# Second cross-attention: weighing V in two parts around the first half of K's projection

## The chip, the cores and the metric

The kernel runs on one core of one Trainium2 chip. The metric is device time in microseconds (us) of one execution. Five engines of the core work side by side, each through its own list of instructions in order: TensorE (PE, with its weight loads shown apart as PEld), VectorE (DVE), ScalarE (ACT), GpSimd (POOL) and SyncE (SP, which issues the transfers). They wait for one another through semaphores.

## The reference

Two layers over x (128 batches of 32 rows by 256) and a context of 128 x 257 x 256. Each layer has a cross-attention to the context, a self-attention and a feed-forward part, every one behind a layer norm and added back to x. The change is in the cross-attention of the second layer, which uses one matrix `Wq` for queries, keys and values, so that its V equals its K:

```python
def _L1_xattn_ref(q, k, v, Wq, Wo):
    Q = _split(q @ Wq.T, N_HEADS)          # 16 heads of 16 columns
    K = _split(k @ Wq.T, N_HEADS)
    V = _split(v @ Wq.T, N_HEADS)
    scores = einsum('bhqd,bhkd->bhqk', Q, K) / sqrt(d_k)
    attn = softmax(scores, axis=-1)
    out = einsum('bhqk,bhkd->bhqd', attn, V)
    return out.transpose(0, 2, 1, 3).reshape(b, s, h * dk) @ Wo.T

x = x + _L1_xattn_ref(_layernorm(x), ctx_1024, ctx_1024, L1_xattn_Wq, L1_xattn_Wo)
```

## The kernel before

The kernel runs six stages one after the other. Both cross-attentions are objects of one class, `CrossAttention`: the first has the tag `x0`, the second `x1`. The second is the one with `self.opening` set, and with `self.v_is_k` (V is a copy of K, turned by DVE and sent through DRAM). No scheduler orders the work: each engine has a method (`tensor`, `scalar`, `vector`, `gpsimd`, `sync`) whose loop over i writes its instructions out in order, and `wait_ge` calls hold them together.

One batch is one step of that loop. In the second cross-attention, step i of `tensor` does, in this order:

- `scores(i)`, L748: 8 matmuls, each with 32 rows of the array and 64 columns, into four banks `ps_score_x` (257 columns each).
- `weigh_v(i - 3)`, L759: the turned probabilities of batch i - 3 by its V. The context of 257 is cut into `SB` = 9 pieces of 32; for each piece 4 matmuls, one for each group of 32 columns of the array, add into one bank `ps_v_x`. That is 36 matmuls, of which each stands in the trace as two records. The last raises the semaphore `pv`.
- every eighth step `project_out`, L780, takes two of three rotating banks `ps_x` (named ps_0, ps_1 and ps_2 in the built program).
- `project_k(i + 2, m)` for m = 0 and m = 1, L242: K of batch i + 2, in two halves of 6 matmuls each, over the whole 128 x 128 array and 258 columns. Each half takes the next `ps_x` bank.
- every second step `turn_weighed`, L768, a transpose; in some steps more (the layer norm's transposes L372, Q's projection).

The others, in the same step: DVE takes the maxima of the scores (`find_max`, L941), turns K into V (`turn_v`, L957), in every second step divides and keeps the weighed V (`keep_weighed`, L969 and L974, which waits for `pv` of the batch weighed in this step), and turns the probabilities of the last step (`turn_prob`, L965). ACT splits the context (L848), takes the four exponentials (L869) and copies K out of its banks (L862). POOL makes the low part of the context (L1105). SP loads the context and sends V to DRAM and back into `v_wide` (L618, L637). `scores(i + 1)` waits for the last exponential of step i; `add_out` (L992, DVE) empties the banks of `project_out`.

Of the kernel before, what the change touches and what calls it, by code (L numbers as in the profile page):

```python
# [17 lines left out]
B, T, D = 128, 32, 256  # L18
# [7 lines left out]
SB = -(-S // 32)  # L26
# [203 lines left out]
def slot(b):  # L230

    return b % BPS // 8 * 8 + b % 2 * 4 + b % 8 // 2


def split_product(pe, out, lhs, rhs, pieces):

    steps = []
    for k in range(pieces):
        (lh, ll), (rh, rl) = lhs(k), rhs(k)
        steps += [(lh, rh), (lh, rl), (ll, rh)]  # L240
    for n, (a, b) in enumerate(steps):
        last = pe.do.matmul(out, a, b, start=n == 0, stop=n == len(steps) - 1)  # L242
    return last
# [303 lines left out]
class CrossAttention:  # L547
# [157 lines left out]
    def tensor(self, pe):  # L705
        s, tag, w, banks = self.s, self.tag, self.w, self.banks

        def project_q(n, m):
            bank, emptied = banks.take(("q", n, m), s.q, tag, n, m, 1)
            self.ln.await_turned(pe, n)  # L710
            if emptied:
                pe.wait_ge(*emptied)
            w["q"].await_split(pe)
            split_product(pe, bank[:, :], lambda k: w["q"].part(k, m * P, (m + 1) * P),
                          lambda k: self.xT.pair(lambda t: t[:, k, :]), KD).then_inc(*s.q_ps.at(tag, n, m))

        def project_k(b, m):
            bank, emptied = banks.take(("k", b, m), s.k, tag, b, m)
            pe.wait_ge(s.ctx_hi, tag, b)
            pe.wait_ge(s.ctx_lo, tag, b)  # L720
            pe.wait_ge(s.pad, tag)
            w["k"].await_split(pe)
            if emptied:
                pe.wait_ge(*emptied)
            split_product(pe, bank[:, 0:S_EVEN], lambda k: w["k"].part(k, m * P, (m + 1) * P),
                          lambda k: self.ctxT[b % 3].pair(lambda t: t[:, k, 0:S_EVEN]), KD).then_inc(*s.k_ps.at(tag, b, m))

        def project_v(b, j):
            bank, emptied = banks.take(("v", b, j), s.v, tag, b, j)
            pe.wait_ge(s.ctx_hi, tag, b)  # L730
            pe.wait_ge(s.ctx_lo, tag, b)
            pe.wait_ge(s.pad, tag)
            w["v"].await_split(pe)
            if emptied:
                pe.wait_ge(*emptied)
            split_product(pe, bank[:, 0:S_EVEN], lambda k: w["v"].part(k, j * P, (j + 1) * P),
                          lambda k: self.ctxT[b % 3].pair(lambda t: t[:, k, 0:S_EVEN]), KD).then_inc(*s.v_ps.at(b, j))

        def scores(b):
            pe.wait_ge(s.k, tag, b, KD - 1)  # L740
            pe.wait_ge(s.q, tag, b // BPS, KD - 1, 1)
            if b:
                pe.wait_ge(s.exp, tag, b - 1, HG - 1)
            for r in range(HG):
                rows = slice(r * T, (r + 1) * T)
                for m in range(KD):
                    q = self.q[b // BPS % 2][rows, m, slot(b), :, :].rearrange("p x q -> p (x q)")
                    ins = pe.do.matmul(self.ps[m * 2 * T:(m + 1) * 2 * T, r, 0:S], q, self.kT[b % 3][rows, m, 0:S],  # L748
                                       start=True, stop=True)
            ins.then_inc(*s.score.at(tag, b))  # L750

        def weigh_v(b):
            pe.wait_ge(s.v_placed[b % 4], tag, b, HG - 1)
            pe.wait_ge(s.prob_T, tag, b)
            if b >= 2:
                pe.wait_ge(s.weighed, tag, b // 2 - 1)
            for n in range(SB):
                for r in range(HG):
                    ins = pe.do.matmul(self.ps_v[r * T:(r + 1) * T, b % 2, :, :], self.probT[b % 3][:, r, n * T:(n + 1) * T],  # L759
                                       self.v_wide[b % 4][:, :, r, n, :], start=n == 0, stop=n == SB - 1)  # L760
            ins.then_inc(*s.pv.at(tag, b))

        def turn_weighed(p):
            bank, emptied = banks.take(("weighed", p), s.attn, tag, p)
            pe.wait_ge(s.weighed, tag, p)
            if emptied:
                pe.wait_ge(*emptied)
            pe.do.transpose(bank[:, 0:P], self.weighed[p % 2][:, :], self.consts["ident"][:, :]).then_inc(*s.weighed_T.at(tag, p))  # L768

        def project_out(a):  # L770
            out = [banks.take(("o", 2 * a + c), s.x_out, tag, 2 * a + c) for c in range(2)]
            pe.wait_ge(s.attn, tag, 4 * a + 3)
            pe.wait_ge(s.w_in[tag, "o"], 0)
            for bank, emptied in out:
                if emptied:
                    pe.wait_ge(*emptied)
            for r in range(HG):
                for c, (bank, _) in enumerate(out):
                    rows = slice(c * 2 * T, (c + 1) * 2 * T)
                    ins = pe.do.matmul(bank[:, 0:D], self.attn[a % 2][rows, r, :, :].rearrange("p k q -> p (k q)"),  # L780
                                       self.w_out[rows, r, :], start=r == 0, stop=r == HG - 1)
            ins.then_inc(*s.o_ps.at(tag, a))

        for b in range(2):
            if not self.v_is_k:
                for half in range(2):
                    project_v(b, half)
            for m in range(KD):
                project_k(b, m)
        pe.wait_ge(s.const_in, "o")  # L790
        for k in range(KD):
            self.ln.turn(pe, 0, k, banks)
        for m in range(KD):
            project_q(0, m)
        for i in range(B + self.lag + 4):
            n, j = i // BPS + 1, i % BPS
            if i < B:
                scores(i)
            if 0 <= i - self.lag < B:
                weigh_v(i - self.lag)  # L800
            a, rest = divmod(i - self.lag - 9, BPS // 2)
            if not rest and a >= 0 and self.opening:
                project_out(a)
            if self.opening and 0 <= i - B - 1 < 2:
                pe.wait_ge(s.exp, tag, B - 1, HG - 1)
                self.opening.project(pe, s, i - B - 1, self.ps[:, i - B - 1, :])
            if i + 2 < B:
                if not self.v_is_k:
                    for half in range(2):
                        project_v(i + 2, half)  # L810
                for m in range(KD):
                    project_k(i + 2, m)
            p, odd = divmod(i - self.lag - 2, 2)
            if not odd and 0 <= p < B // 2:
                turn_weighed(p)
            if self.opening and 0 <= i - B - 3 < 2:
                self.opening.project(pe, s, i - B - 1, self.ps[:, i - B - 1, :])
            if not rest and a >= 0 and not self.opening:
                project_out(a)
            if n < SG and j in (8, 9):  # L820
                self.ln.turn(pe, n, j - 8, banks)
            if self.opening and n == SG and j in (8, 9):
                self.opening.ln.turn(pe, 0, j - 8, banks)
            if self.ready and 0 <= i - (B - 2) < KD:
                self.ready.turn(pe, i - (B - 2), banks)
            if n < SG and j in (12, 13):
                project_q(n, j - 12)
# [1982 lines left out]
```

## Time and profile before

| | |
|---|---|
| median of three plain runs | 2430.67 us (2425.99 to 2437.09) |
| the profiled execution, whole / span of its instructions | 2427.36 / 2425.6 us |
| PE busy over the span | 2249.2 us (93%) |
| DVE, ACT, POOL busy | 1864.7 (77%), 1419.1 (59%), 881.0 us (36%) |
| the second cross-attention (first send of V to the last matmul of `weigh_v`) | 1325.3 to 1902.6 us |

The busy time of an engine is the union of its instructions. The end of a matmul is modelled, so that two matmuls that follow each other overlap in the trace: 0.28 us is shown for one whose successor starts 0.12 us later. Steps between starts are therefore what the text reckons with.

### The profile page before, as it was taken

To read this page: it belongs to the slowest core of one execution; us is meant where nothing else is said; L and a number is where in the kernel's file an instruction comes from. 1 tells how busy PE (TensorE), PEld (TensorE's weight loads), DVE (VectorE), ACT (ScalarE), POOL (GpSimd) and SP (SyncE) were. 2 spreads that over 40 slices of the span, in tenths; PEclk is the share of its full clock that TensorE was granted. 3 is DMA by queue.
4 is the path that set the end of the run, shared out by engine and by line. 5 is a ranking of instruction groups with operands and counts; after the bars stand their busy time and mean duration, and the time that the engine had idled before them with its cause. 6 is when DMAs were issued, how large, how long until landed. Compare 5 with 4: busy or idle time off the path is not lost. (4 is left out here: it accounts for less than half of the span.)

```text
span 2425.6 us, 103432 instructions
## 1 busy us (share of the span) xinstructions
PE 2249.2 (93%) x44156; PEld 1854.3 (76%) x44156; DVE 1864.7 (77%) x3749; ACT 1419.1 (59%) x3825; POOL 881.0 (36%) x769
## 2 busy tenths in 40 slices
PE   7999999999998984999997899999999899999997
PEld 6888888888874553888886677777777678888885
DVE  6777777778786786666665788888889778888886
ACT  5656656666554543555554676777777355555555
POOL 3233333333323121444443633444423543333330
PEclk9999999999999996999998999999999999999999
DMA  6455555555432227555554787778887522222220
GB/s 210 138 157 155 153 155 151 160 155 151 112 81 77 87 86 299 155 165 157 159 163 152 210 226 221 221 222 230 230 220 216 170 77 74 81 81 79 81 81 29
DMA packets 229672, 365.56 MB, mean 151 GB/s; under 512 B 34648, under 2 KB 113116, under 8 KB 227936
## 3 DMA queue, kind: packets, MB, share of 16 engines
q1 hardware_dynamic: 222400, 342.16, 46.9%
q0 software_dynamic: 6816, 16.79, 2.0%
q8 instruction: 351, 5.75, 1.1%
q14 instruction: 105, 0.86, 0.1%
HBM read 203.75 MB, written 78.77 MB: 116 GB/s over the span
## 5 line engine op out<-in xcount | busy, mean ns | idle before, releaser
L869 ACT ACTIVATE prob_x<-ps_score_x,neg_max_x 128x257 f32<-128x257 f32 x1024 | 402.5, 479 | 201.4 <-DVE neg_max_x L941 201.4
L941 DVE TENSOR_REDUCE neg_max_x<-ps_score_x 128x2 f32<-128x514 f32 x512 | 328.4, 682 | 110.9 <-PE ps_score_x L748 109.9
L759 PEld LDWEIGHTS ps_v_x<-v_wide_x,probT_x 128*32 128x32 f32 x18432 | 288.0, 109 | 128.3 <-issue 118.8
L759 PE MATMUL ps_v_x<-v_wide_x,probT_x 128*32 128x68 f32 x18432 | 335.8, 223 | 24.8 <-issue 15.8
L965 DVE STREAM_TRANSPOSE probT_x<-prob_x 128x1152 f32<-128x1152 f32 x256 | 343.9, 1343 | 0.0
L1105 POOL TENSOR_TENSOR ctxT_x_lo<-ready,ctxT_x_hi 128x514 fp32r<-128x514 f32 x128 | 153.0, 1196 | 367.3 <-ACT ctxT_x_hi L848 302.7
L1105 POOL TENSOR_TENSOR split<-loaded,split 128x514 fp32r<-128x514 f32 x128 | 153.3, 1198 | 333.1 <-ACT split L848 304.1
L2635 POOL TENSOR_TENSOR cells_s<-cells_s,moved_s 128x512 f32<-128x512 f32 x128 | 172.4, 1358 | 259.4 <-DMA moved_s<-w_s 187.8
L1221 ACT ACTIVATE loaded<-loaded,neg_max_s 128x32 f32<-128x32 f32 x512 | 156.6, 308 | 122.1 <-DVE neg_max_s L1210 122.1
L242 PE MATMUL ps_x<-split,w_q_x_hi 128*128 128x258 f32 x1024 | 208.0, 300 | 16.8 <-POOL split L1105 10.4
L860 ACT ACTIVATE kT_x<-ps_x,bias_k 128x257 f32<-128x257 f32 x256 | 122.1, 478 | 125.7 <-PE ps_x L242 125.1
L748 PE MATMUL ps_score_x<-kT_x,q_x 32*64 32x257 f32 x4096 | 177.6, 401 | 12.0 <-ACT prob_x L869 7.8
L242 PEld LDWEIGHTS ps_x<-split,w_q_x_hi 128*128 128x128 f32 x1024 | 159.4, 192 | 37.0 <-issue 18.5
L957 DVE STREAM_TRANSPOSE v_x<-ps_x 128x288 f32<-128x288 f32 x256 | 121.3, 480 | 73.0 <-PE ps_x L242 72.6
L242 PE MATMUL ps_x<-ctxT_x_hi,w_v_x_hi 128*128 128x258 f32 x512 | 159.1, 311 | 10.5 <-POOL ctxT_x_lo L1105 10.5
L242 PE MATMUL ps_x<-ctxT_x_hi,w_k_x_hi 128*128 128x258 f32 x512 | 146.4, 286 | 7.1 <-DVE v_x L957 7.0
L2077 POOL DMA_INDIRECT y_out<-y_moe,to_pair_moe x71 | 86.1, 1213 | 179.2 <-DVE y_moe L2056 173.3
L242 PE MATMUL ps_x<-split,w_q_x_lo 128*128 128x258 f32 x512 | 145.7, 285 | 0.0
L242 PE MATMUL ps_x<-ctxT_x_lo,w_v_x_hi 128*128 128x258 f32 x512 | 145.1, 283 | 0.0
L242 PE MATMUL ps_x<-ctxT_x_hi,w_v_x_lo 128*128 128x258 f32 x512 | 145.1, 283 | 0.0
L242 PE MATMUL ps_x<-ctxT_x_lo,w_k_x_hi 128*128 128x258 f32 x512 | 144.7, 283 | 0.0
L242 PE MATMUL ps_x<-ctxT_x_hi,w_k_x_lo 128*128 128x258 f32 x512 | 144.2, 282 | 0.0
(317 smaller groups left out, 6015.4 us busy)
## 6 DMA issues: line engine op xcount, KB each, us to landing
v_wide_x<-v_x SPq DMA_DIRECT2D x512, 76.5 KB, 2.4
v_out_x<-v_x SPq DMA_DIRECT2D x128, 306.0 KB, 4.3
v_wide_x<-v_out_x SPq DMA_DIRECT2D x512, 76.5 KB, 3.1
w_raw_moe<-moe_down SPq DMA_DIRECT2D x71, 512.0 KB, 3.6
ready<-ctx SPq DMA_DIRECT2D x128, 257.0 KB, 3.5
loaded<-ctx SPq DMA_DIRECT2D x128, 257.0 KB, 4.3
moved_s<-w_s SPq DMA_DIRECT2D x256, 128.0 KB
gate_whole<-moe_experts SPq DMA_DIRECT2D x32, 256.0 KB, 3.5
```

The lines of the kernel that those rows point to most:

```text
L242: last = pe.do.matmul(out, a, b, start=n == 0, stop=n == len(steps) - 1)
L748: ins = pe.do.matmul(self.ps[m * 2 * T:(m + 1) * 2 * T, r, 0:S], q, self.kT[b % 3][rows, m, 0:S], start=True, stop=True)
L759: ins = pe.do.matmul(self.ps_v[r * T:(r + 1) * T, b % 2, :, :], self.probT[b % 3][:, r, n * T:(n + 1) * T], self.v_wide[b % 4][:, :, r, n, ...
L860: act.do.activation(out, src, ACT.Identity, bias=self.biases["k"][:, m:m + 1]).then_inc(*s.k.at(tag, b, m))
L869: act.do.activation(self.prob[b % 3][:, r, 0:S], self.ps[:, r, 0:S], ACT.Exp, bias=self.neg_max[b % 2][:, r:r + 1]).then_inc(*s.exp.at(tag ...
L941: dve.do.tensor_reduce(self.neg_max[b % 2][:, r], self.ps[:, r, 0:S], AX_X, ALU.max, negate=True).then_inc(*s.neg_max.at(tag, b, half))
L957: dve.do.transpose(out.rearrange("p x n d -> p n x d"), src.rearrange("p (n x d) -> p n x d", x=2, d=XD)).then_inc(*s.v.at(tag, b, m))
L965: dve.do.transpose(flat(self.probT[b % 3]), flat(self.prob[b % 3])).then_inc(*s.prob_T.at(tag, b))
L1105: pool.do.tensor_tensor(self.ctxT[b % 3].lo[:, :, 0:S], self.ctx_in[g % 2][:, j, :, :], self.ctxT[b % 3].hi[:, :, 0:S].bitcast(F32), ALU.s ...
L1221: ins = act.do.activation(t["prob"][0][:, own], t["shifted"][0][:, own], ACT.Exp, bias=t["neg_max"][e][:, n:n + 1], accum_out=t["sums"][e] ...
L2077: pool.do.indirect_dma_start(self.y_out, bass.IndirectOffsetOnAxis(self.to_pair[:, t:t + 1], 0), self.y[t % 3][:, :], None, bounds_check=2 ...
L2635: pool.do.tensor_tensor(cell, cell, self.moved[e][:, :].rearrange("p (g q) -> p g q", g=GPS), ALU.add).then_inc(*s.r_rot.at(m))
```

## The change

`weigh_v` gets a range of pieces. In the second cross-attention, for i from 3 to 125, the first four pieces (16 matmuls) are issued where all nine stood, and the last five (20 matmuls) between the two halves of K's projection. `pv` is raised after the ninth piece, as before. The waits stand in front of the first part; in front of the second they have been seen and are not issued again. The first cross-attention and the steps outside 3 to 125 stay as they were.

```diff
-        def weigh_v(b):
+        def weigh_v(b, chunks=range(SB)):
             pe.wait_ge(s.v_placed[b % 4], tag, b, HG - 1)
             pe.wait_ge(s.prob_T, tag, b)
             if b >= 2:
                 pe.wait_ge(s.weighed, tag, b // 2 - 1)
-            for n in range(SB):
+            for n in chunks:
                 for r in range(HG):
...
-            ins.then_inc(*s.pv.at(tag, b))
+            if n == SB - 1:
+                ins.then_inc(*s.pv.at(tag, b))
...
             if i < B:
                 scores(i)
+            between = self.opening and i >= self.lag and i + 2 < B
             if 0 <= i - self.lag < B:
-                weigh_v(i - self.lag)
+                weigh_v(i - self.lag, range(SB // 2) if between else range(SB))
...
                 for m in range(KD):
                     project_k(i + 2, m)
+                    if between and m == 0:
+                        weigh_v(i - self.lag, range(SB // 2, SB))
```

On PE, in a plain step of the second cross-attention, before the change (`ps_v_x` is the weighed V, `ps_x` K's projection):

```order
L748 MATMUL ps_score_x<-kT_x,q_x 64x257 x8
L759 MATMUL ps_v_x<-v_wide_x,probT_x 32x68 x36
L242 MATMUL ps_x<-split,w_q_x_hi 128x258 x2
L242 MATMUL ps_x<-split,w_q_x_lo 128x258
L242 MATMUL ps_x<-split,w_q_x_hi 128x258 x2
L242 MATMUL ps_x<-split,w_q_x_lo 128x258
L242 MATMUL ps_x<-split,w_q_x_hi 128x258 x2
L242 MATMUL ps_x<-split,w_q_x_lo 128x258
L242 MATMUL ps_x<-split,w_q_x_hi 128x258 x2
L242 MATMUL ps_x<-split,w_q_x_lo 128x258
L748 MATMUL ps_score_x<-kT_x,q_x 64x257 x8
```

And the same step after it:

```order
L748 MATMUL ps_score_x<-kT_x,q_x 64x257 x8
L759 MATMUL ps_v_x<-v_wide_x,probT_x 32x68 x16
L242 MATMUL ps_x<-split,w_q_x_hi 128x258 x2
L242 MATMUL ps_x<-split,w_q_x_lo 128x258
L242 MATMUL ps_x<-split,w_q_x_hi 128x258 x2
L242 MATMUL ps_x<-split,w_q_x_lo 128x258
L759 MATMUL ps_v_x<-v_wide_x,probT_x 32x68 x20
L242 MATMUL ps_x<-split,w_q_x_hi 128x258 x2
L242 MATMUL ps_x<-split,w_q_x_lo 128x258
L242 MATMUL ps_x<-split,w_q_x_hi 128x258 x2
L242 MATMUL ps_x<-split,w_q_x_lo 128x258
```

The 36 matmuls became 16 and 20, with six of the twelve projection matmuls between them; in the whole program there are 123 such places, all in the second cross-attention.

On PE in a step with the output's projection, before, with the banks' numbers (L780 writes ps_2 and ps_0; DVE empties them):

```order
L780 MATMUL ps_0_x1<-w_o_x1,attn0_x1 128x256
L242 MATMUL ps_1_x1<-split_16736,w_q_x1_hi 128x258 x2
L242 MATMUL ps_1_x1<-split_16736,w_q_x1_lo 128x258
L242 MATMUL ps_1_x1<-split_16736,w_q_x1_hi 128x258 x2
L242 MATMUL ps_1_x1<-split_16736,w_q_x1_lo 128x258
L242 MATMUL ps_2_x1<-split_16736,w_q_x1_hi 128x258 x2
L242 MATMUL ps_2_x1<-split_16736,w_q_x1_lo 128x258
```

And after (L781 is the line that was L780):

```order
L781 MATMUL ps_0_x1<-w_o_x1,attn0_x1 128x256
L242 MATMUL ps_1_x1<-split_16736,w_q_x1_hi 128x258 x2
L242 MATMUL ps_1_x1<-split_16736,w_q_x1_lo 128x258
L242 MATMUL ps_1_x1<-split_16736,w_q_x1_hi 128x258 x2
L242 MATMUL ps_1_x1<-split_16736,w_q_x1_lo 128x258
L759 MATMUL ps_v_x1<-v_wide1_x1,probT0_x1 32x68 x20
L242 MATMUL ps_2_x1<-split_16736,w_q_x1_hi 128x258 x2
L242 MATMUL ps_2_x1<-split_16736,w_q_x1_lo 128x258
```

The second half of K's projection, which needs a bank that the output's projection has just filled, now stands behind 20 matmuls of the weighed V.

## Rows read from the trace of the kernel before

**Rows 1.** Engines in one stretch: length, busy us (instructions) of each, clock, DMA share, GB/s.

```profile
1350.00:1885.00 535.00, 500.88 (x12548) 398.03 (x12546) 458.86 (x854) 382.50 (x985) 208.25 (x164) 0.99 0.80 224
```

**Rows 2.** Groups by line, 1350 to 1885 us: count, busy us, mean ns, idle before.

```profile
L759 PE MATMUL ps_v_x<-v_wide_x,probT_x 128*32 128x68 f32 x8712 | 162.8, 224 | 19.8 <-issue 14.9 <-DMA v_wide_x<-v_out_x 4.7
```

**Rows 3.** Order of time on PE, 1487.7 to 1491.7 us: start, length, what.

```profile
1487.60 0.28 PE L242 MATMUL ps_x<-split,w_q_x_lo 128*128 128x258 f32 x1
1487.72 0.27 PE L768 MATMUL ps_x<-constants,weighed_x 128*128 128x128 f32 x1
1487.93 0.69 PE L748 MATMUL ps_score_x<-kT_x,q_x 32*64 32x257 f32 x16
1488.55 1.28 PE L759 MATMUL ps_v_x<-v_wide_x,probT_x 128*32 128x68 f32 x72
1489.75 0.51 PE L242 MATMUL ps_x<-split,w_q_x_hi 128*128 128x258 f32 x2
1490.10 0.28 PE L242 MATMUL ps_x<-split,w_q_x_lo 128*128 128x258 f32 x1
...
1491.17 0.28 PE L242 MATMUL ps_x<-split,w_q_x_lo 128*128 128x258 f32 x1
1491.38 0.69 PE L748 MATMUL ps_score_x<-kT_x,q_x 32*64 32x257 f32 x16
```

**Rows 4.** Order of time on PE, 1488.45 to 1488.55 us.

```profile
1488.19 0.42 PE L748 MATMUL ps_score_x<-kT_x,q_x 32*64 32x257 f32 x8
```

**Rows 5.** Order of time on PE near the end of the stage, 1901.2 to 1901.65 us.

```profile
1901.34 0.27 PE L768 MATMUL ps_x<-constants,weighed_x 128*128 128x128 f32 x1
1901.54 0.33 PE L759 MATMUL ps_v_x<-v_wide_x,probT_x 128*32 128x68 f32 x8
```

**Rows 6.** Order of time of the weight loads, 1487.9 to 1491.7 us.

```profile
1488.54 1.11 PEld L759 LDWEIGHTS ps_v_x<-v_wide_x,probT_x 128*32 128x32 f32 x72 [0.39 <-issue]
1489.75 0.30 PEld L242 LDWEIGHTS ps_x<-split,w_q_x_hi 128*128 128x128 f32 x2
```

**Rows 7.** Who waited for whom, 1350 to 1885 us: total us, times, longest.

```profile
PE ps_v_x L759 <- issue: 14.9, 20, 1.8
...
PE ps_score_x L748 <- ACT prob_x L869: 4.8, 10, 1.3
...
PE ps_v_x L759 <- DMA v_wide_x<-v_out_x: 4.7, 4, 2.2
PE ps_x L242 <- issue: 4.0, 4, 2.5
...
PE ps_x L242 <- DVE X L992: 2.4, 11, 0.2
...
PE ps_x L372 <- ACT kT_x L862: 1.4, 3, 0.5
```

**Rows 8.** Order of time on PE, 1507.2 to 1507.35 us.

```profile
1507.30 0.27 PE L759 MATMUL ps_v_x<-v_wide_x,probT_x 128*32 128x68 f32 x4 [1.50 <-issue]
```

**Rows 9.** Order of time on PE, 1510.2 to 1513.25 us.

```profile
1513.21 0.26 PE L759 MATMUL ps_v_x<-v_wide_x,probT_x 128*32 128x68 f32 x4 [1.78 <-issue]
```

**Rows 10.** Engines between these two, as in rows 1.

```profile
1507.29:1513.20 5.91, 4.13 (x127) 3.35 (x127) 4.52 (x8) 4.00 (x10) 1.28 (x1) 1.00 1.03 301
```

**Rows 11.** The page's queues: packets, MB, share of 16 engines' span.

```profile
q8 instruction: 351, 5.75, 1.1%
```

**Rows 12.** Order of time on PE, 1498.3 to 1500.7 us.

```profile
1499.91 0.51 PE L242 MATMUL ps_x<-split,w_q_x_hi 128*128 128x258 f32 x2 [0.22 <-DVE X L992]
```

**Rows 13.** Order of time on DVE, 1488 to 1491.2 us.

```profile
1488.72 1.29 DVE L941 TENSOR_REDUCE neg_max_x<-ps_score_x 128x2 f32<-128x514 f32 x2 [1.28 <-PE ps_score_x L748]
...
1490.68 0.17 DVE L969 RECIPROCAL inv_x<-ps_v_x 128x8 f32<-128x8 f32 x1
...
1491.16 1.37 DVE L965 STREAM_TRANSPOSE probT_x<-prob_x 128x1152 f32<-128x1152 f32 x1
```

**Rows 14.** Order of time on ACT, 1488 to 1491.5 us.

```profile
1489.51 1.57 ACT L869 ACTIVATE prob_x<-ps_score_x,neg_max_x 128x257 f32<-128x257 f32 x4 [0.52 <-DVE neg_max_x L941]
```

## The prediction

> **What bounds the kernel now.** I read the busy time by stretch first. In 1350 to 1885 us, the body of the second cross-attention, PE is busy 500.9 of 535.0 us and DVE, the next, 458.9 [rows 1]. PE is idle for 34.1 us there, and that is all that a longer list on PE can hide in. Then the order of time on PE. In a plain step scores, weighed V and projection follow each other with no idle time marked, scores to scores in 1491.38 - 1487.93 = 3.45 us [rows 3]. The chain across the engines has little room, but some: the last exponential ends at 1489.51 + 1.57 = 1491.08, 0.30 before the scores that wait for it [rows 3, 14]. Last the waits, which say what the 34.1 us are [rows 7]: PE waits 24 times for "issue" (14.9 + 4.0 = 18.9 us), 13 times for ACT (4.8 + 1.4 = 6.2), 4 times for V coming back from DRAM (4.7), 11 times for DVE to empty a bank of the output's projection (2.4). So this stage is PE's, and time added to PE's list counts, less what it takes out of these waits.
>
> **What the change adds.** No instruction is added or removed on any engine, and no wait; no transfer moves in SP's or POOL's queue. What is new is that PE changes its form of matmul (32 columns of the array for `weigh_v`, all 128 for the projection) four times in a step where it did twice. I take the price from one step [rows 3].
>
> The weighed V lasts from 1488.55 to the projection's start at 1489.75, 1.20 us. Its 72 records end at 1.28, and one lasts 0.22 [rows 2], so the last starts 1.06 after the first, in 71 intervals of 0.0149. At that pace 72 take 1.07. Entry and exit cost 1.20 - 1.07 = 0.13.
>
> The projection lasts from 1489.75 to the scores at 1491.38, 1.63 us. The row at 1489.75 holds its first two matmuls, so the third starts at 1490.10 and the twelfth at 1491.17: nine steps in 1.07, 0.119 each. Twelve take 1.43. Entry and exit cost 0.20.
>
> Each stay in a form thus costs 0.13 and 0.20 over its steady pace. After the change there are two stays of each: 0.33 us more a step, and 123 such steps: 0.33 x 123 = 41 us before any hiding.
>
> The one exit that no row of this stage has is from the projection straight into `weigh_v`; above it went into the scores, 0.21 after the last start. The nearest: a transpose over the whole array is followed by scores 0.21 later (1487.72 to 1487.93) and by `weigh_v` 0.20 later, 1901.34 to 1901.54 [rows 3, 5]. Scores and `weigh_v` cost the same to enter, so I keep 0.21. Bounds: as within one form, 0.12 (1487.60 to 1487.72 [rows 3]), which takes 0.09 x 123 = 11 off: 30 us; and as from the scores into `weigh_v`, 0.36 (1488.19 to 1488.55 [rows 3, 4]), which adds 18: 59 us. Below the 30 there would have to be no pause on the way back either; that is a rival.
>
> The loads show why. Within `weigh_v` and within the projection the next load runs under the present matmul, but `weigh_v`'s first load comes 0.39 after the last load of the scores, and the projection's first load starts only with its matmul at 1489.75 [rows 3, 6]. The Trainium skill, TensorEngine Tiling (Array Packing), section Tiling Modes, says that a change of tiling mode, not of tile alone, drains TensorE. By that rule each change costs, as these rows show; by the rule in TensorE: Matmul & The Clock Gate, Part 2, that the next load is pulled ahead of matmuls in flight, it would cost nothing and the sum would be 0. The rows side with the first.
>
> **What takes it back.** The "issue" waits. Two that follow each other, at 1507.30 and 1513.21, are 127 matmuls and 127 loads apart [rows 8 to 10]; the instruction queue brings 5.75 MB in 351 packets, 16.4 KB each [rows 11]. I read them as PE at the end of a block of instructions whose successor has not landed, while the DMA engines are full (share 1.03 there). A step holds (12548 + 12546) records over 8712 / 72 = 121 steps, 207 [rows 1, 2]; a block of about 256 lasts 1.24 steps, and 1.24 x 0.33 = 0.41 us longer afterwards. If a block lands as long after its request as now, each of 24 waits gives back up to 0.41, at most 10 us. A little more should go, as the 50 records by which a block exceeds a step lie within a run of 144 of `weigh_v` less often when that run is cut into 64 and 80. I take 12 of 18.9.
>
> The Trainium skill, Runtime: NRT & Kernel Launch, section Instruction fetch mechanics, says that such a crossing is mostly hidden. The waits of up to 2.5 us [rows 7] say otherwise here; by that rule nothing would come back and the sum would be 12 higher.
>
> The ACT waits: `scores(i + 1)` then has 0.33 more behind `exp`, and ten waits of 0.48 mean shrink below 0.2. I take 5 of 6.2. V's return has three steps more of 0.33, 1.0 us on waits of 1.2 mean: 4 of 4.7. The bank of `add_out`: the half that waits for it [rows 12] now comes behind 20 more matmuls, about 0.8 us; the wait goes: 2.4, and with the lead of the matmul's modelled end (0.16 each, 0.28 shown against a step of 0.12) 4. Sum 12 + 5 + 4 + 4 = 25, of 34.1 idle.
>
> **What could be late next.** `pv` is raised later: six projection matmuls (0.71) and one pair of changes (0.33), 1.04 us. It came at 1488.55 + 1.28 = 1489.83, and DVE wants it at 1490.68 [rows 3, 13], 0.85 after. So DVE waits 0.2 in every second step, in front of `turn_prob` and the next maxima. Now these end and begin about 1492.5, against scores that end at 1491.38 + 0.69 = 1492.07, so DVE is 0.4 late already; but PE's next scores come 0.33 later as well, so the cover holds, and I cost it at nothing. If the cover were gone, 0.2 x 61 = 12 us. ACT's copy of K's first half could start earlier, but ACT is in the exponentials until 1491.08; nothing there.
>
> Sum: +41 - 25 = +16. From the profiled execution, 2427.4 + 16 = 2443; it lies 3.3 below the median of the three runs, from which it would be 2447. I say 2444.
>
> **The rivals.**
> - *Nothing is taken back.* The blocks of instructions are requested as PE goes through them and queue behind transfers that PE's own steps release. If both stretch, the fetch waits stay, and only ACT, V and the bank give: 41 - 13 = +28; with nothing at all, +41: 2455 to 2468. For it: the share of 1.03 between the two waits [rows 10]. Against it: outside such spots the share is 0.80 [rows 1], and the data to move is the same over a longer time.
> - *All of it is taken back.* At the low bound of the exit, 30 us, all the idle time of 34.1 would cover it: -4 to +5, 2424 to 2433, no change. For it: PE's waits of all kinds are as large as the cost. Against it: 34.1 includes waits longer than 0.41 each, which a step of 0.33 can't remove.
> - *Faster.* The pause at the change of form is not in the forms but in what follows in each place; between the halves the load is pulled ahead, and entering and leaving cost as little as a step. Then the gross cost is 0, and the shorter runs of `weigh_v` and the freed bank still remove waits: half of the fetch waits (9) and 4: -13, 2414 to 2418. That is what the pull-ahead rule of the Trainium skill (TensorE: Matmul & The Clock Gate, Part 2) would make of this place. It decides if the first matmul of the second part starts within 0.12 us of the projection's last. Against it: 0.20 and 0.21 at every change from the whole array [rows 3, 5].
>
> **How the numbers follow.** About 0.5% (12 us) is what can be told from no change here: faster below 2418.5, slower above 2442.8. The forecast, most of the cost in PE and most of the waits gone (+5 to +26), has 0.62, of which 0.36 lies above that line and 0.26 below. Nothing taken back 0.16, slower. All taken back 0.15, same. Faster 0.07, of which 0.01 stays within. Slower 0.52, same 0.42, faster 0.06. The range: from 2432, which leaves out most of the two lower rivals, to 2462, which holds the lower half of the costly rival.
>
> **What would show it.** In the changed profile the last projection matmul of the first half should be followed by `weigh_v` about 0.21 us later, and the first matmul of the second half should be about 0.22 before its next; a plain step should last 3.78 us, not 3.45. PE's "issue" waits at `weigh_v` should fall below 10 us, those for L992 to nothing, and PE's idle time in the stage to about 10. The other stages should last as before. Wrong would be: a plain step still of 3.45 us (no price for the change of form), issue waits as large as now (nothing taken back), or DVE's wait for `ps_v_x` growing to where the scores wait for ACT.

## The result, and the profile after

The change makes the kernel slower: a median of 2482.4 us over five runs, against 2437.1 for the kernel before timed beside it; ratio 1.0207 (95% interval 1.0185 to 1.0229), about 50 us. The forecast was 2444 with a range from 2432 to 2462: right in its sign, a third of the size. Here and below, what a kernel is said to cost is its ratio applied to the kernel before, which can differ from the difference of the two medians (45 us here). The ratios are those of fast executions alone: one of the twelve of e3, at 4213 us, is left out of its ratio.

The stage first. In the trace of the changed kernel the second cross-attention's last matmul of `weigh_v` stands at 1959.2 us instead of 1902.6, and its first send of V within 2 us of where it was: the stage alone took 55 us more in the profiled execution (span 2481.1 against 2425.6). A plain step after the change, in order of time on PE (start, length, engine, line, operation):

```profile
1492.27 0.69 PE L748 MATMUL ps_score_x<-kT_x,q_x 32*64 32x257 f32 x16
1492.89 0.68 PE L759 MATMUL ps_v_x<-v_wide_x,probT_x 128*32 128x68 f32 x32
...
1494.21 0.28 PE L242 MATMUL ps_x<-split,w_q_x_lo 128*128 128x258 f32 x1
1494.42 0.80 PE L759 MATMUL ps_v_x<-v_wide_x,probT_x 128*32 128x68 f32 x40
...
1496.07 0.45 PE L748 MATMUL ps_score_x<-kT_x,q_x 32*64 32x257 f32 x5
```

This answers to [rows 3]. The step lasts 1496.07 - 1492.27 = 3.80 us, where 3.78 was forecast and 3.45 stood before. The projection's last start at 1494.21 is followed by the second part of V at 1494.42, 0.21 later, the value taken between the two bounds. In this plain step the price of the changes of form is as reckoned.

Now the waits of the changed kernel, 1350 to 1890 us (engine, line, what it waited for: total us, times, longest), which answer to [rows 7]:

```profile
PE ps_x L242 <- DVE X L996: 30.2, 13, 2.3
PE ps_score_x L748 <- ACT prob_x L873: 2.7, 2, 1.8
...
PE ps_v_x L759 <- issue: 0.3, 1, 0.3
```

The "issue" waits of 18.9 us are all but gone (one of 1.1 us follows at 1890.9), more than was forecast. But the wait for `add_out` (L996 now, L992 before), which was to vanish, grew from 2.4 us to 30.2, 2.3 each time; to 1945 us it is 34.8 us, one wait in each of the 15 split steps that project the output. One of these steps, on PE:

```profile
1508.30 0.68 PE L759 MATMUL ps_v_x<-v_wide_x,probT_x 128*32 128x68 f32 x32
1508.91 2.00 PE L781 MATMUL ps_x<-w_o_x,attn_x 64*128 64x256 f32 x16
1510.84 0.51 PE L242 MATMUL ps_x<-split,w_q_x_hi 128*128 128x258 f32 x2
...
1511.75 0.80 PE L759 MATMUL ps_v_x<-v_wide_x,probT_x 128*32 128x68 f32 x40
1514.87 0.51 PE L242 MATMUL ps_x<-split,w_q_x_hi 128*128 128x258 f32 x2 [2.32 <-DVE X L996]
```

And on DVE, the same step:

```profile
1509.69 0.83 DVE L961 STREAM_TRANSPOSE v_x<-kT_x 128x288 f32<-128x288 f32 x2
1512.62 0.21 DVE L973 RECIPROCAL inv_x<-ps_v_x 128x8 f32<-128x8 f32 x1 [2.10 <-PE ps_v_x L759]
...
1513.14 1.37 DVE L969 STREAM_TRANSPOSE probT_x<-prob_x 128x1152 f32<-128x1152 f32 x1
1514.43 0.71 DVE L996 TENSOR_TENSOR X<-X,ps_x 128x256 f32<-128x256 f32 x2
```

Read the two together. The output's projection has filled its banks by 1510.9. DVE is free at 1510.52, but its next instruction is `keep_weighed` (L973), and that waits for `pv`, which now comes only when the second part of V is through, at 1511.75 + 0.80 = 1512.55. Behind it on DVE stand the product, `turn_prob` (1.37) and only then `add_out`, which empties the bank that the second half of K's projection needs. So PE has nothing to do from the end of the second part until 1514.87: 2.32 us, the length of DVE's chain from L973 to the first `add_out`. Before the change V was weighed whole ahead of the output's projection, and DVE ran this chain while PE projected. The order of time in the kernel before shows it:

```profile
1496.77 2.00 PE L780 MATMUL ps_x<-w_o_x,attn_x 64*128 64x256 f32 x16
...
1497.70 0.17 DVE L969 RECIPROCAL inv_x<-ps_v_x 128x8 f32<-128x8 f32 x1
...
1499.47 0.71 DVE L992 TENSOR_TENSOR X<-X,ps_x 128x256 f32<-128x256 f32 x2
```

What follows the wait costs too. Busy times by stretch (length, PE, PEld, DVE, ACT, POOL, granted clock, DMA share, GB/s), behind one of the waits, which ends at 1475.43:

```profile
1475.90:1479.30 3.40, 3.40 (x18) 2.37 (x16) 2.05 (x10) 0.39 (x1) 0.00 (x0) 0.50 0.16 60
```

The granted clock is 0.50 there, the lower of TensorE's two levels (1.2 and 2.4 GHz). Over 1350 to 1885 us it averages 0.96, where [rows 1] have 0.99. Six matmuls of Q's projection fall into this stretch. The first two:

```profile
1476.56 0.63 PE L242 MATMUL ps_x<-xT_first_hi,w_q_x_hi 128*128 128x512 f32 x1
1476.99 0.63 PE L242 MATMUL ps_x<-xT_first_lo,w_q_x_hi 128*128 128x512 f32 x1
```

That is 0.43 us from one to the next. In the kernel before the same pair stands 0.24 apart:

```profile
1538.06 0.40 PE L242 MATMUL ps_x<-xT_first_hi,w_q_x_hi 128*128 128x512 f32 x1
1538.30 0.40 PE L242 MATMUL ps_x<-xT_first_lo,w_q_x_hi 128*128 128x512 f32 x1
```

Six such steps lose 6 x 0.19 = 1.1 us.

### The profile page after: what moved, and what is told of

It is laid out like the page before. It is cut to its first block and busy times, and to the rows that moved or that the text cites. A ratio compares the mean times of both kernels' runs of the same rounds, so it can differ in the third digit from the quotient of the medians.

```text
span 2481.1 us, 103432 instructions
## 1 busy us (share of the span) xinstructions
PE 2301.3 (93%) x44156; PEld 1878.9 (76%) x44156; DVE 1870.8 (75%) x3749; ACT 1422.2 (57%) x3825; POOL 881.4 (36%) x769
## 5 line engine op out<-in xcount | busy, mean ns | idle before, releaser
L759 PEld LDWEIGHTS ps_v_x<-v_wide_x,probT_x 128*32 128x32 f32 x18432 | 293.5, 109 | 127.0 <-issue 104.9
L759 PE MATMUL ps_v_x<-v_wide_x,probT_x 128*32 128x68 f32 x18432 | 358.3, 225 | 8.4 <-DMA v_wide_x<-v_out_x 4.0
L242 PE MATMUL ps_x<-split,w_q_x_hi 128*128 128x258 f32 x1024 | 229.3, 316 | 43.4 <-DVE X L996 34.8
L242 PEld LDWEIGHTS ps_x<-split,w_q_x_hi 128*128 128x128 f32 x1024 | 161.8, 196 | 74.1 <-DVE X L996 37.3
L242 PE MATMUL ps_x<-ctxT_x_hi,w_v_x_hi 128*128 128x258 f32 x512 | 159.0, 311 | 10.5 <-POOL ctxT_x_lo L1109 10.5
L866 ACT ACTIVATE kT_x<-ps_x 128x257 f32<-128x257 f32 x256 | 98.9, 397 | 112.4 <-PE ps_x L242 110.7
L242 PE MATMUL ps_x<-ctxT_x_hi,w_k_x_hi 128*128 128x258 f32 x512 | 146.5, 286 | 6.7 <-DVE v_x L961 6.6
L242 PE MATMUL ps_x<-split,w_q_x_lo 128*128 128x258 f32 x512 | 148.3, 290 | 0.0
L242 PE MATMUL ps_x<-ctxT_x_lo,w_v_x_hi 128*128 128x258 f32 x512 | 145.0, 283 | 0.0
L242 PE MATMUL ps_x<-ctxT_x_hi,w_v_x_lo 128*128 128x258 f32 x512 | 144.9, 283 | 0.0
L242 PE MATMUL ps_x<-ctxT_x_lo,w_k_x_hi 128*128 128x258 f32 x512 | 144.9, 283 | 0.0
```

The costliest lines, as they stand in the source:

```text
L866: act.do.activation(out, src, ACT.Copy).then_inc(*s.k.at(tag, b, m))
```

## The experiments

The theory after the result: the changes of form cost 41 us and the lost waits give most of it back, as forecast; what was not foreseen is a new wait in the 15 steps with the output's projection, because on DVE `add_out` stands behind a `keep_weighed` that waits for the second part of V (the bank theory). Rivals: nothing was taken back and the price of the switches is the loss; the fetch waits went only because of the long waits; DVE is late in those steps by its load.

### e1_whole_at_out: those steps left whole

```diff
-            between = self.opening and i >= self.lag and i + 2 < B
+            between = self.opening and i >= self.lag and i + 2 < B and (i - self.lag - 9) % (BPS // 2)
```

(The condition leaves step 4 whole as well, which projects no output: 107 split steps, not the 108 of the expectation.)

> The change, but V is weighed whole in the 15 steps that project the output (108 split steps are left). Bank theory (PE waits 2.5 us in each of those steps for DVE's add_out, which now stands behind the second part of V, and runs at half clock after it): the L996 waits (32.5 us on PE) fall to about 3, no half clock in the stage, about 50 us less than the change: 2428 to 2440, level with before. Price theory (the loss is the switches of form alone and nothing is taken back): only 15 x 0.33 = 5 us less, about 2477. Third theory (the fetch waits went only because the long waits let the transfers catch up): issue waits at weigh_v come back to 10 us or more and the time is about 2450.

Measured: 2440.0 us, ratio to before 1.0035 (1.0018 to 1.0052), 42 us less than the change. Its waits, 1350 to 1890 us:

```profile
PE ps_v_x L759 <- issue: 5.5, 6, 1.7
...
PE ps_x L242 <- DVE X L996: 2.6, 12, 0.2
PE ps_x L242 <- issue: 1.2, 1, 1.2
```

The wait for `add_out` is back at 2.6 us. The price theory fell: 107 switched steps cost 8 us in all, so most of their price is taken back. The third theory fell as well: without any long wait for `add_out`, the issue waits stay at 6.7 us. One expectation failed in part: a stretch at the lower clock is left in the stage, at 1856.1 us, behind an issue wait of 1.7 us.

### e7_only_at_out: only those steps split

```diff
-            between = self.opening and i >= self.lag and i + 2 < B
+            between = self.opening and i >= self.lag + 9 and i + 2 < B and not (i - self.lag - 9) % (BPS // 2)
```

> The other half of e1: V in two parts only in the 15 steps that project the output, whole in the 108 others. If those steps alone carry what was not foreseen: 15 x 0.33 = 5 us for the switches, 32 us of waits for add_out, 10 to 14 us for the half clock after them, less about 4 of the old bank wait and 5 to 10 of fetch and ACT waits next to them: 2465 to 2475, 35 to 42 us over before, with half-clock stretches as in the change. If the long waits only exist because every step is split and DVE is late from the steps ahead: 5 to 10 us over before.

Measured: 2465.2 us, ratio 1.0144 (1.0127 to 1.0161), 35 us. Fifteen steps of 128 carry 70% of the loss. Its waits, 1350 to 1920 us:

```profile
PE ps_x L242 <- DVE X L996: 32.5, 14, 2.3
DVE inv_x L973 <- PE ps_v_x L759: 31.6, 16, 3.0
```

The same waits of 2.3 us (the fifteenth ends at 1923.6, behind this stretch), with the other steps whole: they don't come from lateness that split steps hand on. DVE's wait for V (L973) has the same size.

### e2_out_first: add_out ahead of keep_weighed on DVE

```diff
+            a, rest = divmod(i - self.lag - 9, BPS // 2)
+            if self.opening and not rest and a >= 0:
+                add_out(2 * a)
+                add_out(2 * a + 1)
             if not odd and 0 <= p < B // 2 and self.v_is_k:
                 keep_weighed(p)
             if 1 <= i <= B:
                 turn_prob(i - 1)
-            a, rest = divmod(i - self.lag - 9, BPS // 2)
-            if self.opening and not rest and a >= 0:
-                add_out(2 * a)
-                add_out(2 * a + 1)
```

> The change with all 123 split steps, but on DVE add_out stands in front of keep_weighed instead of behind turn_prob. Bank theory: DVE adds the output without waiting for the second part of V, the L996 wait of PE goes to 0 to 2 us, no half clock; +41 for the switches, less about 25 fetch waits, 8 ACT waits and 4 of the old bank wait: 2433 to 2445. Price theory: the order on DVE changes nothing, about 2480.

Measured: 2444.8 us, ratio 1.0055 (1.0035 to 1.0075); 37 us less than the change by moving two DVE instructions in the steps that project the output, with all 123 splits in place. DVE in such a step now:

```profile
1393.12 0.75 DVE L996 TENSOR_TENSOR X<-X,ps_x 128x256 f32<-128x256 f32 x2 [0.44 <-PE ps_x L781]
1394.79 0.21 DVE L973 RECIPROCAL inv_x<-ps_v_x 128x8 f32<-128x8 f32 x1 [0.91 <-PE ps_v_x L759]
```

`add_out` fills the gap in which DVE waited for V, and PE has no wait for L996 left. What PE still waits for, 1350 to 1890 us, among others:

```profile
PE ps_x L242 <- ACT kT_x L866: 4.4, 6, 0.9
...
PE ps_v_x L759 <- issue: 2.8, 6, 0.8
PE ps_x L242 <- issue: 1.9, 2, 1.4
```

The granted clock over 1350 to 1885 us is 0.99 again:

```profile
1350.00:1885.00 535.00, 519.30 (x12271) 397.77 (x12271) 451.40 (x834) 375.17 (x962) 205.58 (x161) 0.99 0.78 220
```

This kernel is what the forecast described, and it stands 13 us above before, where the forecast had +16; how far the terms agree is told below.

### e4_out_odd: the output's projection one step later

```diff
-            a, rest = divmod(i - self.lag - 9, BPS // 2)
+            a, rest = divmod(i - self.lag - 9 - bool(self.opening), BPS // 2)
```

(in `tensor` and, for `add_out`, in `vector`; DVE's order within a step is the change's.)

> The change with the output's projection and its add_out one step later, in a step without keep_weighed; DVE's order inside the step is the change's. If PE waits because add_out stands behind a keep_weighed that waits for the second part of V: no such wait in these steps, 2435 to 2447. If DVE is merely late under its load there: a wait of 1 to 2 us stays in each of 15 steps, 2455 to 2470.

Measured: 2443.5 us, ratio 1.0056 (1.0035 to 1.0077). In odd steps DVE has no `keep_weighed`, and with it the long waits go, as in e2. Not all: 6.8 us stay in 7 waits, six of 0.77 us and one of 2.2.

```profile
PE ps_x L242 <- DVE X L996: 6.8, 7, 2.2
```

The DVE rows ahead of the longest of these waits show why:

```profile
1860.26 1.37 DVE L969 STREAM_TRANSPOSE probT_x<-prob_x 128x1152 f32<-128x1152 f32 x1
1861.56 0.39 DVE L322 BATCH_NORM_STATS2 ln_stats_s<-X 128x6 f32<-128x256 f32 x1
...
1863.92 1.29 DVE L945 TENSOR_REDUCE neg_max_x<-ps_score_x 128x2 f32<-128x514 f32 x2
...
1867.14 0.71 DVE L996 TENSOR_TENSOR X<-X,ps_x 128x256 f32<-128x256 f32 x2
```

The next layer norm's statistics stand in the step ahead, from 1861.56 to 1863.92, and DVE is late by them. In the kernel's order such statistics stand one step ahead of seven of these projections, and the trace has seven waits. So load can make this wait too, but only there, and without `pv` in the chain.

### e5_pad: slower steps with V whole

```diff
+            if self.opening and m and 5 <= b:
+                split_product(pe, bank[:, 0:S_EVEN], lambda k: w["k"].part(k, m * P, (m + 1) * P),
+                              lambda k: self.ctxT[b % 3].pair(lambda t: t[:, k, 0:S_EVEN]), 1)
             split_product(pe, bank[:, 0:S_EVEN], lambda k: w["k"].part(k, m * P, (m + 1) * P),
                           lambda k: self.ctxT[b % 3].pair(lambda t: t[:, k, 0:S_EVEN]), KD).then_inc(*s.k_ps.at(tag, b, m))
```

> The kernel before, V weighed whole, with three of the six matmuls of K's second half issued once more ahead of it in 123 steps (their result is overwritten): 3 x 0.12 = 0.36 us more a step, 44 us before hiding, close to the 0.33 of the switches. Pace theory (the fetch waits shrink because a block of instructions lasts longer): issue waits of PE fall from 18.9 us to below 7 as in the change without the bank waits, ACT waits below 4, and the time is 2433 + 44 - 25 to 30 = 2447 to 2452. Run theory (they shrink because the run of 144 records of weigh_v is cut): issue waits stay above 11, 2455 to 2465.

Measured: 2449.1 us, ratio 1.0066 (1.0050 to 1.0081): 16 us for 44 us of work that does nothing. Its waits, 1350 to 1890 us (the lines stand three lower in this kernel, L762 is L759):

```profile
PE ps_v_x L762 <- issue: 6.8, 9, 2.6
```

6.8 us of issue waits against 18.9 before, just within the 7 of the pace theory. No split is needed for the fetch waits to shrink; it is enough that the steps take longer. Counted in the same stretch, at L759 and L242, e1, e2, e4, e5 and e7 have 3.9 to 6.8 us of them, the change 0.3, e6 12.4, and e3, at the pace of the kernel before, 15.9. In e7, with 3.9, most steps are as long as before, so the length of the single step is not all that counts.

PE's idle time in the stretch of [rows 1] falls from 34.1 us to 535.00 - 520.80 = 14.2:

```profile
1350.00:1885.00 535.00, 520.80 (x12569) 426.86 (x12559) 447.75 (x829) 373.71 (x956) 206.35 (x161) 0.99 0.78 219
```

### e3_before_out_first: the kernel before with e2's order on DVE

The diff on DVE is that of e2, on the kernel before.

> The kernel before, V weighed whole, with DVE's add_out in front of keep_weighed. Its own bank waits (2.4 us on PE, 4 with the matmuls' ends) go: 1 to 4 us less, 2429 to 2432. If the earlier add_out makes DVE wait for the output's projection and delays the turned probabilities, 0 to 5 us more.

Measured: 2434.7 us, ratio 1.0008 (0.9994 to 1.0022). Nothing that can be told from no change. The bank waits go from its list, and PE's waits for ACT's copy of K take their place (lines as in the kernel before, 1350 to 1890 us):

```profile
DVE X L992 <- PE ps_x L780: 18.2, 15, 2.4
...
PE ps_x L242 <- ACT kT_x L862: 5.8, 6, 1.1
```

DVE now stands 15 times waiting for the output's projection, with the turned probabilities queued behind it. So the order alone, without the split, is worth nothing; the 37 us of e2 belong to the chain that the split had made.

### e6_around_scores: the two parts of V on either side of the scores

```diff
+            between = self.opening and i >= self.lag and i + 2 < B
+            if between:
+                weigh_v(i - self.lag, range(SB // 2))
             if i < B:
                 scores(i)
-            between = self.opening and i >= self.lag and i + 2 < B
             if 0 <= i - self.lag < B:
-                weigh_v(i - self.lag, range(SB // 2) if between else range(SB))
+                weigh_v(i - self.lag, range(SB // 2, SB) if between else range(SB))
```

K's projection is in one piece again, and `add_out` stands as in e2.

> V in two parts again, but the first part stands in front of the scores and the second behind them; K's projection is in one piece, and add_out stands in front of keep_weighed. By the steps between forms this adds an exit into the scores of 0.15 instead of a stay in the projection of 0.20, about 0.14 us a step, 17 us in all. If the fetch waits and ACT waits go as in the change (25 to 30 us), 2422 to 2432, faster than both. If the first part, ahead of the scores, waits for DVE's keep_weighed of the step before, or delays the scores for DVE and ACT, slower: 2440 to 2460.

Measured: 2455.2 us, ratio 1.0093 (1.0072 to 1.0115). The hope fell, and the second sentence of the expectation held. Its waits, 1350 to 1890 us:

```profile
PE ps_v_x L759 <- DVE weighed_x L978: 13.1, 32, 0.4
PE ps_v_x L759 <- issue: 8.2, 8, 2.3
```

The first part, 0.6 us earlier, runs into `keep_weighed` of the step before, 32 times; and more of the issue waits stayed. No version tried beats the kernel before.

## Why the prediction was wrong

**Right, with its size.** The change of form: 0.33 us a step forecast, 3.80 - 3.45 = 0.35 measured in a plain step, and 0.21 at the one exit that no row of the stage had. The measured step is no free switch. It agrees with the drain that the Trainium skill (TensorEngine Tiling (Array Packing), Tiling Modes) states. Two readings on the way were off and did no harm. Counted with the scores' own form, a plain step changes form three times before and five times after, not two and four; the difference, which the sum uses, is two. And the row at 1488.19 holds eight records, the last of which starts at 1488.24, so the upper bound of the exit is 0.31, not 0.36, and 53 us, not 59.

**Right, too small.** The fetch waits: 12 of 18.9 forecast, 14 gone in e2 and nearly all in the change. That they are waits for instructions was only a reading, but the trace of the kernel before bears it out: the 20 of them over 0.3 us lie whole multiples of 256 of PE's records apart, to within two, and each ends 1.3 to 1.6 us after a packet of the instruction queue has landed. The arithmetic by block (0.41 us on each of 24 waits, 10 in all) falls short; e5, where nothing but the pace was to change, takes away 12. In e7 they shrink in steps that are no longer than before, so the block's own duration is not the whole cause. That transfers pile up less ahead of a block when the stage has more time (share 0.78 in e2 against 0.80 in [rows 1]) fits, but no run here changed the transfers alone, and it stays open.

**Right.** DVE's wait for `pv` in every second plain step: 0.2 forecast, 0.18 in the trace. The scores cover it as forecast: PE's waits at the scores for ACT's exponentials fell from 4.8 us to 2.7. The wait on DVE:

```profile
1495.29 0.21 DVE L973 RECIPROCAL inv_x<-ps_v_x 128x8 f32<-128x8 f32 x1 [0.18 <-PE ps_v_x L759]
```

**The step that failed.** "The bank of `add_out`: the half that waits for it [rows 12] now comes behind 20 more matmuls, about 0.8 us; the wait goes". It moved PE's side of the wait by 0.8 us and left DVE's side where it was. But `add_out` is issued behind `keep_weighed` in those very steps (the output is projected in even ones), and the paragraph after it says that `pv` comes later. There it was reckoned with a plain step alone: 1.04 us, hidden by 0.85 of slack and the next scores. In a step with the output's projection, PE's 1.93 us for it stand between the two parts as well, and DVE waits 2.10, not 0.2. Followed through, second part, `keep_weighed`, `turn_prob`, `add_out`, bank, second half of K is one closed chain: V's second part had been put ahead of an instruction that waits for what DVE does after it. The term was -4 us; it is +34.8 on PE, and the half clock behind it.

**The sum, put right.** e2 leaves this chain out: +13. The rest of the change's 50 us is 37. In the two traces the stage, from the first send of V to the last matmul of `weigh_v`, differs by 40 us (631.9 against 591.9). Of it 34.8 are the waits. The lower clock adds, by an estimate from the steps between starts in the two traces, 18 to 24 us in 13 places (1.2 to 2.0 in most, 3.5 in the longest). Against these, PE's other waits from 1350 us to the end of the stage are 10 us less in the change than in e2 (9.7 against 19.5), 4 of them issue waits and 4 waits for ACT's copy of K. That makes 43 to 49, so 3 to 9 us too much; the price of the lower clock is known only roughly. e1 and e7 part the steps the other way: 8 and 35 us, 43 of 50.

**Near in part by luck.** That e2 lies at +13, near the +16, does not confirm the terms. The forecast took 25 us out of PE's idle time in the stretch of [rows 1]; in e2 it falls from 34.1 to 15.7, by 18. V's return gives the 4 that were forecast, the fetch waits 2 more. But of the waits for ACT, which were to lose 5 of 6.2 us, the change keeps 3.6, and in e2 they are 8.9, because K's projection now waits for ACT's copy, as it does in e3 with the same order on DVE. And 123 steps of 0.35 are 43 us, less 18 are 25, not 13. About 5 of the 12 between are the modelled ends of matmuls, which hide 0.16 of each wait, for 29 waits fewer; the others no row shows.

**The range.** The rival that reached furthest up, nothing taken back, gave 2455 to 2468 and would have been nearest, though 14 us short and for a wrong reason: more of the fetch waits was taken back than forecast. That a new wait takes the place of the one removed was not weighed for the bank, only for the scores.

## What to carry to other kernels

When an instruction is moved behind others on one engine, follow everything that it releases to its end, in each kind of step, and not only in the plain one: here a rare step of 1 in 8 carried 70% of the loss. An in-order engine hands a wait on to all that is queued behind it, whatever that depends on; an instruction that frees a buffer belongs ahead of one that waits for the slowest producer. And where an engine often waits for its instructions, added work costs a good deal less than its length: 44 us of it cost 16.

## What the runs showed of the hardware that was not expected

A single wait of 2.3 us in a stage that else keeps PE busy went with a stretch at the lower clock, which began at the wait's end or up to 1.7 us from it, in 13 of 15 cases in the change and in 12 of 15 in e7; in e2 and e4, without the long waits or with few, no such stretch lies between 1372 and 1910 us. The length of the wait does not decide alone. Issue waits of 1.7 to 2.9 us went with such a stretch once in e1, once in e3 and three times in e6, while one of 2.45 us in the kernel before (to 1441.8) and one of 2.6 us in e5 (to 1856.9) did not. What decides is not shown.

And 369 wholly redundant matmuls of 258 columns (123 steps x 3), 44 us at their pace, made the kernel only 16 us longer. Of the 28 us between, 12 came out of waits for instructions and 8 out of PE's other idle time; the last 8 no row shows.
